# Post-norm attention and gated MLP over eight sequences: a rebuilt setup, three-unit rounds in the first chunk, and split statistics for the last rows

## The chip, the cores and the metric

The kernel runs on the 8 cores of one Trainium2 chip. Each core takes one of the 8 sequences and they exchange nothing. The time is the device time of the slowest core in microseconds (us).

## The reference

For each sequence `x` (4096 x 1024, float32):

```
q, k, v = x @ Wq.T + bq, x @ Wk.T + bk, x @ Wv.T + bv          # 64 wide each
S_t     = sigmoid(decay)[:, None] * S_{t-1} + outer(v_t, k_t)  # 64 x 64
o_t     = S_t @ q_t
a       = layernorm(x + (x + o @ Wo.T + bo))
g, u    = a @ wg.T, a @ wu.T                                   # wg, wu, wd: int32 / 127, 3072 hidden
out     = layernorm(a + (silu(g) * u) @ wd.T)
```

## The kernel before

**Chunks and phases.** A core works through 8 chunks of 512 rows (4 row groups of 128). Each chunk has two phases; a phase has gate/up blocks (`gu_step`, L351 is its matmul) for half of the hidden width and then down rounds (`dn_step`, L397). The matrix products use a Strassen-like scheme of 7 products (`PROD`) on sums of quarter matrices. Each operand is a high half and a low half (`x1H`/`x1L`, `hH`/`hL`): ScalarE casts the high one, GpSimd or VectorE subtracts it to get the low one. While chunk c is in its blocks, the projections, the decayed scan and the first layernorm of chunk c+1 are threaded in at fixed steps. The order of work on each of the five engines is written out by hand; semaphores join them, and each engine takes its list strictly in order.

**Setup (chunk 0).** Nothing can be threaded in front of chunk 0, so its attention part runs by itself. SyncE issues the loads of `wqkvT` and of the 8 transposed tiles of x (`load_xs`, L1100); ScalarE casts them (L470), GpSimd takes the low halves (`x_lo`, L1001), TensorE forms q, k, v in PSUM banks 6 and 7 (L246 to L248). VectorE builds the powers of the decay (L841 to L859) and adds the bias (L626). Scores, scan and states follow (L256 to L282). Then, per row group, in the order `XORD` = 2, 0, 3, 1: TensorE projects into banks 6 and 7 (`proj`, L296, L297), VectorE adds twice the row and takes the statistics (`res1`, L680 to L686), GpSimd forms 1/sqrt(var+eps) (`rstd`, L991, L995), VectorE normalises (`ln1`, L691), TensorE transposes (`x1t`, L305) into banks 4 and 5, ScalarE copies out (`y_copy`, L493). A half of the chunk's columns has the quarter sums (`x1_sum`, L710 to L721), the casts (`x1_hi`, L503) and the low halves (`x1_lo`, L1008 on GpSimd, L728 on VectorE).

**Weights in chunk 0.** The int32 weights come as 36 units of 1 MB in HBM, 6 buffers of which lie in SBUF. GpSimd's queue loads a unit as 512 KB of f16 (`load_unit`, L975), VectorE forms three sums and a difference of its quarters (`unit`, L735 to L748), SyncE's queue writes the 7 quarters back to HBM (`write_unit`, L1113, 896 KB), and later chunks load those. The units are handled in pairs: 18 stages, each a gu block (2 units) or a down round (2 units, 14 steps of 4 matmuls). `load_pair`, on GpSimd at step 1 of the stage after, waits for the end of the stage that used the buffers. VectorE sums a pair at steps 6 and 10 of the stage ahead; units 0 to 3 are summed in the setup, 0 and 1 ahead of `res1`, 2 and 3 after the last `x1_lo`. SyncE takes its list in order: `write_unit` 0 to 3, which wait for those sums, then the first `load_xs` of chunk 1 (L1105). ScalarE casts that tile in block 0, ahead of the first silu (L541). A step of a down round ends in one VectorE addition into the row (`dn`, L825).

**The end.** The last chunk's last down round has 14 steps. VectorE takes the statistics of row group 2 before step 12, those of 3, 0 and 1 after step 13 (L696, L698), GpSimd forms the factors, VectorE normalises all four (L953), and GpSimd's queue stores them (L966) and waits for the landings (L1093).

## Time and profile before

| | us |
|---|---|
| median of 3 runs (2041.51 to 2140.94) | 2042.27 |
| the profiled execution | 2042.88 |
| its span on the slowest core (core 1) | 2041.3 |
| spans of the 8 cores | 2034.1 to 2041.3 |
| TensorE busy in the span | 1934.1 (95%) |
| VectorE, ScalarE, GpSimd busy | 1164.6, 633.7, 500.5 |
| mean granted TensorE clock, cores 0 to 7 | 0.976 to 0.979 |

A matmul of 256 columns occupies TensorE for about half as long at the full clock as at half clock, so a stretch has to be read with its granted clock. A row that names an idle time gives it in brackets with the event that ended it. TensorE is busy nearly throughout; what the rows of interest show lies in the first 364 us (setup and chunk 0) and in the last 23 us.

### The profile page before, as it was taken

Reading aid. Unit: us, or ns where it says so; the run is one execution under the profiler, and the core shown is the slowest. Engines: PE = TensorE matmul, PEld = TensorE weight load, DVE = VectorE, ACT = ScalarE, POOL = GpSimd, SP = SyncE. Lnnn points to the kernel's source line nnn. Section 1 sums busy time; section 2 is a strip of 40 time slices with the busy share of each in tenths; the row PEclk is TensorE's granted clock in tenths of the full one; section 3 lists DMA queues with packets and bytes.
Section 4 is the critical chain, followed back from the end, with each engine's and each line's share of the span. In section 5 each row is a group of like instructions: output and inputs, shape, how many; then the busy total and the mean of one; then the engine's idle time right before and its main releaser. Section 6 shows DMA issues by size and latency. Waiting matters only on the chain.

```text
span 2041.3 us, 42079 instructions; the slowest of 8 cores (2034.1 to 2041.3 us)
## 1 busy us (share of the span) xinstructions
PE 1934.1 (95%) x14887; PEld 1453.6 (71%) x14887; DVE 1164.6 (57%) x1993; ACT 633.7 (31%) x1189; POOL 500.5 (25%) x531
## 2 busy tenths in 40 slices
PE   4399988999999999999999999999999999999995
PEld 3277674886859678695868868596786958677782
DVE  6568889553655555554655536655565546554353
ACT  2243243331333223331343313332243313423230
POOL 3353144220143101430123201431014301231011
PEclk7699999999999999999999999999999999999998
DMA  8369987773537535483544735375354734446422
GB/s 187 102 155 203 206 204 169 224 240 114 176 119 222 186 115 171 135 253 125 173 138 157 241 109 177 122 222 186 122 171 135 244 133 161 147 139 201 130 98 104
DMA packets 113475, 337.62 MB, mean 165 GB/s; under 512 B 9557, under 2 KB 41814, under 8 KB 113272
## 3 DMA queue, kind: packets, MB, share of 16 engines
q1 hardware_dynamic: 98808, 282.37, 43.1%
q0 software_dynamic: 14464, 52.57, 11.6%
q8 instruction: 124, 2.03, 0.4%
q14 instruction: 79, 0.65, 0.1%
HBM read 303.97 MB, written 49.81 MB: 173 GB/s over the span
## 4 chain that ended last, share of the span: by engine, by line
PE 89%; DVE 5%; issue 3%; DMA 2%; ACT 1%; POOL 0%; DVEq 0%; SPq 0%; ACTq 0%; POOLq 0%
PE pb L351 55%; PE pb L397 27%; PE pb L305 1%; DMA xs<-xT 1%; PE pb L246 1%; PE pb L248 1%; PE pb L247 1%; DVE xt L825 1%; PE pb L297 1%; PE pb L296 1%; DMA ws<-xT 1%; DVE st L684 0%; DVE xt L680 0%; PE pb L264 0%; PE pb L282 0%
## 5 line engine op out<-in xcount | busy, mean ns | idle before, releaser
L351 PE MATMUL pb<-x1H,wreg 128*128 128x256 f16 x5376 | 1183.8, 273 | 28.8 <-ACT ws L517 20.4
L351 PE MATMUL pb<-x1L,wreg 128*128 128x256 bf16 x5376 | 1183.6, 273 | 0.0
L351 PEld LDWEIGHTS pb<-x1H,wreg 128*128 128x128 f16 x5376 | 526.8, 98 | 99.5 <-issue 32.8
L351 PEld LDWEIGHTS pb<-x1L,wreg 128*128 128x128 f16 x5376 | 526.7, 98 | 65.2
L397 PE MATMUL pb<-wreg,hH 128*128 128x512 f16 x1344 | 510.5, 380 | 12.8 <-DVE xt L825 11.6
L397 PE MATMUL pb<-wreg,hL 128*128 128x512 f16 x1344 | 510.3, 380 | 0.0
L1012 POOL TENSOR_TENSOR hL<-ws,hH 128x512 bf16<-128x512 f32 (+1 forms) x210 | 207.0, 995 | 988.7 <-ACT hH L533 988.5
L825 DVE SCALAR_TENSOR_TENSOR xt<-pb,xt 128x512 f32<-128x512 f32 x280 | 188.3, 688 | 258.7 <-PE pb L397 255.9
L533 ACT CAST hH<-ws 128x512 f16<-128x512 f32 (+1 forms) x378 | 211.4, 573 | 239.5 <-DVE ws L798 139.7
L397 PEld LDWEIGHTS pb<-wreg,hH 128*128 128x128 f16 x1344 | 131.6, 98 | 176.4 <-issue 27.5
L397 PEld LDWEIGHTS pb<-wreg,hL 128*128 128x128 bf16 x1344 | 131.7, 98 | 149.6 <-issue 1.1
L517 ACT COPY ws<-pb 128x512 f32<-128x512 f32 (+1 forms) x162 | 86.7, 535 | 438.9 <-PE pb L351 438.5
L766 DVE TENSOR_TENSOR ws<-pb,ws 128x512 f32<-128x512 f32 (+1 forms) x108 | 67.3, 631 | 207.8 <-ACT ws L517 163.6
L1008 POOL TENSOR_TENSOR x1L<-ws,x1H 128x512 bf16<-128x512 f32 x106 | 136.4, 1318 | 143.9 <-ACT x1H L503 143.7
L1001 POOL TENSOR_TENSOR xl<-xs,xh 128x512 bf16<-128x512 f32 x56 | 66.3, 1183 | 213.8 <-ACT xh L470 213.6
L785 DVE TENSOR_TENSOR ws<-pb,ws 128x512 f32<-128x512 f32 (+1 forms) x108 | 67.7, 631 | 84.1 <-PE pb L351 83.8
L810 DVE TENSOR_TENSOR hL<-ws,hH 128x512 bf16<-128x512 f32 x168 | 107.6, 696 | 4.1 <-ACT hH L533 3.7
L756 DVE TENSOR_TENSOR ws<-pb,ws 128x512 f32<-128x512 f32 (+1 forms) x108 | 64.5, 625 | 62.0 <-PE pb L351 57.7
L503 ACT CAST x1H<-ws 128x512 f16<-128x512 f32 x112 | 64.0, 621 | 76.1 <-DVE ws L721 29.2
L526 ACT COPY ws<-pb 128x512 f32<-128x512 f32 (+1 forms) x108 | 58.3, 540 | 56.7 <-PE pb L351 56.3
L680 DVE SCALAR_TENSOR_TENSOR xt<-xt,pb 128x512 f32<-128x512 f32 x64 | 41.0, 682 | 47.4 <-PE pb L297 47.4
L779 DVE SCALAR_TENSOR_TENSOR ws<-pb,ws 128x512 f32<-128x512 f32 (+1 forms) x54 | 34.1, 631 | 58.8 <-PE pb L351 48.0
(128 smaller groups left out, 1459.0 us busy)
## 6 DMA issues: line engine op xcount, KB each, us to landing
wreg<-wgu_s SPq DMA_DIRECT2D x294, 512.0 KB, 3.5
wreg<-wdn_s SPq DMA_DIRECT2D x98, 768.0 KB, 4.3
wgu_s<-wreg SPq DMA_DIRECT2D x24, 896.0 KB, 9.5
xt<-x POOLq DMA_DIRECT2D x32, 512.0 KB, 6.7
out<-xt POOLq DMA_DIRECT2D x32, 512.0 KB, 6.8
xs<-xT SPq DMA_DIRECT2D x56, 256.0 KB, 4.7
wreg<-wguT POOLq DMA_DIRECT2D x24, 512.0 KB, 10.5
wdn_s<-wreg SPq DMA_DIRECT2D x12, 896.0 KB, 10.2
```

Source lines behind the costliest of these rows:

```text
L351: ins = e.matmul(bank[:, uu * 256:(uu + 1) * 256], wreg[:, wb[uu] + ku * 128:wb[uu] + ku * 128 + 128], xsrc[:, off:off + 256], start=(OPEN ...
L397: ins = e.matmul(bank[:, :], hsrc[:, off:off + 128], wreg[:, wo:wo + 512], start=(OPENS[m] and kt == kts[0] and xi == 0), stop=(kt == kts[ ...
L517: e.copy(WS({0: E1G, 4: R1G, 8: R2G}[k], w), PB[0][:, 0:w]).then_inc(a_cp, 1)
L533: e.copy(HT(hH, p, J, u), WS(HSRC(b, p), width(u))).then_inc(a_hi, 1)
L756: e.tensor_tensor(buf, PB[k][:, 0:w], buf, ALU.add).then_inc(v_c, 1)
L766: e.tensor_tensor(buf, PB[k - 5][:, 0:w], buf, ALU.add).then_inc(v_c, 1)
L785: e.tensor_tensor(buf, PB[k - 8][:, 0:w], buf, ALU.add).then_inc(v_c, 1)
L810: e.tensor_tensor(HT(hL, p, J, u), WS(HSRC(b, p), width(u)), HT(hH, p, J, u), ALU.subtract).then_inc(v_lo, 1)
L825: e.scalar_tensor_tensor(dst, PB[DBANK[BANK[m]][s]][:, :], float(QSC / HSC), dst, ALU.mult, ALU.add).then_inc(v_dn, 1)
L1001: e.tensor_tensor(XL(n, kt), XS(n, kt), XH(n, kt), ALU.subtract).then_inc(g_xl, 1)
L1008: e.tensor_tensor(XC(x1L, p, hf), Y(y, hf), XC(x1H, p, hf), ALU.subtract).then_inc(g_xc, 1)
L1012: e.tensor_tensor(HT(hL, p, J, u), WS(HSRC(b, p), width(u)), HT(hH, p, J, u), ALU.subtract).then_inc(g_lo, 1)
```

## The change

**Setup.** The x tiles come ahead of the first weight units in the queues, and `wqkvT` in two halves with a semaphore each. The low halves of the x tiles are shared between GpSimd (even) and VectorE (odd). The decay is loaded one value to a partition and its powers take one instruction instead of two each, between the other VectorE work. Units 0 and 1 are summed on GpSimd, 2 and 3 in block 0. The row groups go in order 0 to 3 and each has two PSUM banks of its own (0 to 7). GpSimd forms a bias `nb` beside the factor, and ScalarE normalises the rows (`ln1_0`). The casts and low halves of x1 have a new order (`XHI0`, `XLO0_G`, `XLO0_V`), and for the second half of the columns they are taken partly inside block 0, whose temporaries move to other tiles for that. SyncE issues the first two x tiles of chunk 1 ahead of the unit writes.

**First chunk.** A phase has two down rounds of three units instead of three of two (16 stages, `STAGE`). A stage's units are reloaded at its own last step (`reload`). Units are summed at the steps of `SUMS`. The 8 ring loads of chunk 1 are issued 5 after the first round of the last phase and 3 after the second.

**Last rows.** The statistics are taken by halves as the steps finish them, VectorE normalises row groups 2 and 0, ScalarE 3 and 1, and SyncE's queue stores them.

```diff
+STAGE = []
+for _ph in range(2):
+    STAGE += [[_ph * 18 + 2 * _j, _ph * 18 + 2 * _j + 1] for _j in range(6)]
+    STAGE += [[_ph * 18 + 12 + 3 * _r + _i for _i in range(3)] for _r in range(2)]
...
+    if _round and not _after:
+        SUMS[_q - 1, 6], SUMS[_q - 1, 10], SUMS[_q, 1] = _us
+    elif _round:
+        SUMS[_q - 1, 4], SUMS[_q - 1, 11], SUMS[_q, 1] = _us
+    elif _q == 9:
+        SUMS[_q - 1, 6], SUMS[_q - 1, 13] = _us
+    else:
+        SUMS[_q - 1, 6], SUMS[_q - 1, 10] = _us
...
-NB0, ND0 = 12, 6 * 14
-XORD = (2, 0, 3, 1)
+NB0, ND0 = 12, 4 * 14
+XORD = lambda n: (2, 0, 3, 1) if n > 0 else (0, 1, 2, 3)
+XHI0 = ((0, 2), (0, 1), (1, 2), (1, 1), (0, 3), (0, 6), (0, 5), (0, 7), (0, 4),
+        (1, 6), (1, 5), (1, 7), (1, 4), (1, 3))
+XLO0_G = ((0, 2), (0, 1), (1, 2), (1, 1), (0, 3), (0, 7), (0, 4), (1, 4), (1, 3))
+XLO0_V = ((0, 6), (0, 5), (1, 6), (1, 5), (1, 7))
...
             if c == 0:
-                return [((ph * 3 + j) * 14, (2 * j, 2 * j + 1), j) for j in range(3)]
+                return [((ph * 2 + j) * 14, (3 * j, 3 * j + 1, 3 * j + 2), j) for j in range(2)]
...
 # TensorE
             for i in range(NSUB):
-                proj(0, i)
-                if i > 0:
-                    x1t(0, i - 1, 4)
-            x1t(0, NSUB - 1, 4)
+                proj(0, i, 2 * i)
+            for i in range(NSUB):
+                x1t(0, i, 2 * i)
...
 # ScalarE
+            def ln1_0(i):
+                e.wait_ge(g_rs1, i + 1)
+                e.activation(xrow(0, i), xrow(0, i), AF.Identity, bias=nb[:, i:i + 1],
+                             scale=sd1[:, i:i + 1]).then_inc(a_ap1, 1)
...
+            ao_hi0(0)
+            ao_hi0(1)
+            ln1_0(0)
+            y_copy(0, 0, 0)
+            ln1_0(1)
+            x1_hi0(0, 2)
+            x1_hi0(0, 1)
+            y_copy(0, 1, 2)
+            ln1_0(2)
+            x1_hi0(1, 2)
+            x1_hi0(1, 1)
+            y_copy(0, 2, 4)
+            ln1_0(3)
+            for p in (3, 6, 5, 7, 4):
+                x1_hi0(0, p)
+            y_copy(0, 3, 6)
...
+                            if b == 0 and k < 5:
+                                for p in {0: (), 1: (6, 5), 2: (7,), 3: (4,), 4: (3,)}[k]:
+                                    x1_hi0(1, p)
...
+            ln2_last(NCH - 1, 3, 2)
+            ln2_last(NCH - 1, 1, 4)
...
 # VectorE
+            def power(k):
+                w = 1 << k
+                settle()
+                step(e.tensor_scalar(dp[:, w:2 * w], dp[:, 0:w], dp[:, w - 1:w], dsm[:, 192:193],
+                                     ALU.mult, ALU.mult))
+                if k < 7:
+                    step(e.tensor_scalar(dm[:, w:2 * w], dm[:, 0:w], dm[:, w - 1:w], dsm[:, 193:194],
+                                         ALU.mult, ALU.mult))
...
+            e.tensor_tensor(wo2[0:64, :], wo_s[0:64, :], wo1[0:64, :], ALU.subtract)
+            at(0)
...
+            def last_rows(c, base, i):
+                if i in (3, 9, 11, 12, 13):
+                    e.wait_ge(v_dn, base + i + 1)
+                if i == 3:
+                    bnh(c, 0, 0)
+                    bnh(c, 1, 0)
+                if i == 9:
+                    bnh(c, 2, 1)
+                    bnh(c, 3, 1)
+                if i == 11:
+                    for s in (2, 3):
+                        bnh(c, s, 0)
+                        bna(s)
+                if i == 12:
+                    bnh(c, 0, 1)
+                    bna(0)
+                    ln2_last(c, 2, 1)
+                if i == 13:
+                    bnh(c, 1, 1)
+                    bna(1)
+                    ln2_last(c, 0, 3)
...
 # GpSimd
-                    load_unit(2 * pair)
-                    load_unit(2 * pair + 1)
+            def reload(q):
+                ph, j = q // 8, q % 8
+                if STAGE[q][0] + NUB < len(UNITS):
+                    if j < 6:
+                        e.wait_ge(p_st, (ph * 6 + j + 1) * 14)
+                    else:
+                        e.wait_ge(p_dn, (ph * 2 + j - 6 + 1) * 14)
+                    for U in STAGE[q]:
+                        if U + NUB < len(UNITS):
+                            load_unit(U + NUB)
...
+            x_lo(0, 0)
+            x_lo(0, 2)
+            x_lo(0, 4)
+            load_x(0, 0)
             load_unit(0)
-            for kt in range(ND):
-                x_lo(0, kt)
+            x_lo(0, 6)
+            load_x(0, 1)
             load_unit(1)
-            for i in range(NSUB):
-                load_x(0, XORD[i])
+            for i in range(2, NSUB):
+                load_x(0, i)
             for U in range(2, NUB):
                 load_unit(U)
+            for U in range(2):
+                unit(U)
             for i in range(NSUB):
-                s = XORD[i]
-                rstd(v_mv1, i + 1, sd1, mv1, s, s + 1, g_rs1)
-            for hf in range(2):
-                for part in range(2):
-                    x1_lo(0, hf, part)
+                rstd_nb(v_mv1, i + 1, sd1, mv1, i, g_rs1)
+                if i % 2 == 1:
+                    x1_lo0(i // 2, 2)
+                    x1_lo0(i // 2, 1)
+            for hf, p in XLO0_G[4:]:
+                x1_lo0(hf, p)
...
             for j, s in enumerate((2, 3, 0, 1)):
-                rstd(v_mv2, (NCH - 1) * NSUB + j + 1, sd2, mv2, s, s + 1, g_rs2)
-            for j, s in enumerate((2, 3, 0, 1)):
-                store(NCH - 1, s, j)
+                rstd_nb(v_mv2, (NCH - 1) * NSUB + j + 1, sd2, mv2, s, g_rs2)
...
 # SyncE
+            if NCH > 1:
+                load_xs(1, 0)
+                load_xs(1, 1)
-            for U in range(4):
+            for U in range(2):
                 write_unit(U)
...
+            for s, done, at in ((2, v_ap2, c * NSUB + 1), (3, a_ap2, 1), (0, v_ap2, c * NSUB + 2), (1, a_ap2, 2)):
+                e.wait_ge(done, at)
+                e.dma_start(out=out_h[:, c * NSUB + s, :], in_=xrow(c, s)).then_inc(d_fin[s], 16)
```

## Rows read from the trace of the kernel before

**Rows 1.** Stretches: length, busy time of TensorE, its weight loads, VectorE, ScalarE, GpSimd; clock, DMA.
```profile
41.00:82.00 41.00, 14.91 (x48) 8.28 (x48) 27.61 (x42) 11.10 (x20) 12.68 (x15) 0.54 0.34 82
82.00:115.00 33.00, 16.35 (x116) 13.00 (x117) 10.93 (x21) 8.08 (x18) 9.49 (x11) 0.70 0.56 148
115.00:186.00 71.00, 70.99 (x669) 63.46 (x667) 59.44 (x121) 33.39 (x93) 36.95 (x52) 1.00 0.93 190
186.00:230.00 44.00, 39.96 (x196) 18.12 (x195) 39.75 (x86) 2.69 (x6) 6.44 (x11) 1.00 1.01 212
230.00:314.00 84.00, 78.35 (x688) 66.07 (x687) 68.91 (x153) 33.71 (x97) 35.07 (x51) 1.00 0.89 200
314.00:364.00 50.00, 42.28 (x202) 19.86 (x201) 44.78 (x71) 14.11 (x28) 22.42 (x22) 0.97 0.72 182
364.00:2018.20 1654.20, 1651.44 (x12840) 1248.18 (x12838) 880.34 (x1416) 518.04 (x912) 354.95 (x338) 1.00 0.51 164
```

**Rows 2.** Timeline of TensorE in the setup and block 0: start, length, instruction, idle before.
```profile
24.68 0.25 PE L248 MATMUL pb<-wqh,hL 128*128 128x192 bf16 x1
...
41.05 0.59 PE L296 MATMUL pb<-wo,ao 128*128 128x512 bf16 x1 [3.68 <-DVE dsm L877]
...
50.48 1.94 PE L305 MATMUL pb<-idn,xt 128*128 128x128 f32 x8 [4.09 <-DVE xt L691]
...
82.12 0.37 PE L351 MATMUL pb<-x1H,wreg 128*128 128x256 f16 x1 [4.87 <-POOL x1L L1008]
...
107.06 0.37 PE L351 MATMUL pb<-x1H,wreg 128*128 128x256 f16 x1 [16.53 <-ACT ws L517]
```

**Rows 3.** The chain of work that ended last, at block 0: start, length, what.
```profile
90.41 13.83 DMA xs<-xT
```

**Rows 4.** Timeline of ScalarE in the setup.
```profile
13.61 0.62 ACT L470 CAST hL<-ws 128x512 bf16<-128x512 f32 x1 [3.40 <-DMA ws<-xT]
...
21.62 1.05 ACT L571 CAST wo<-xt 128x1024 bf16<-128x1024 f32 x1 [0.58 <-DMA xt<-wo_pad]
...
52.51 1.07 ACT L493 COPY ws<-pb 128x512 f32<-128x512 f32 x2 [12.26 <-PE pb L305]
```

**Rows 5.** Timeline of VectorE in the setup.
```profile
26.67 1.15 DVE L626 TENSOR_TENSOR qkv<-pb,bqb 128x192 f32<-128x192 f32 x4
...
43.69 1.28 DVE L680 SCALAR_TENSOR_TENSOR xt<-xt,pb 128x512 f32<-128x512 f32 x2
...
46.64 1.28 DVE L680 SCALAR_TENSOR_TENSOR xt<-xt,pb 128x512 f32<-128x512 f32 x2
...
78.52 0.69 DVE L710 TENSOR_TENSOR ws<-ws 128x512 f32<-128x512 f32 x1 [3.23 <-ACT ws L493]
...
80.89 1.64 DVE L715 TENSOR_TENSOR ws<-ws 128x512 f32<-128x512 f32 x1
```

**Rows 6.** Groups of GpSimd by shape over the span: busy, mean ns, idle before.
```profile
L1008 POOL TENSOR_TENSOR x1L<-ws,x1H 128x512 bf16<-128x512 f32 x106 | 136.4, 1318 | 143.9 <-ACT x1H L503 143.7 <-issue 0.2
...
L995 POOL TENSOR_TENSOR sd<-sd,nhalf 128x1 f32<-128x1 f32 x8 | 5.2, 653 | 1.2
L991 POOL TENSOR_SCALAR sd<-mv 128x1 f32<-128x1 f32 x8 | 3.4, 423 | 73.3 <-DVE mv L698 39.7 <-DVE mv L686 33.6
```

**Rows 7.** Waits from 107 to 364 us: total, times, longest.
```profile
PE pb L397 <- DVE xt L825: 11.6, 10, 4.3
```

**Rows 8.** DMA issues on the page: count, KB each, median us to landing.
```profile
wgu_s<-wreg SPq DMA_DIRECT2D x24, 896.0 KB, 9.5
...
wreg<-wguT POOLq DMA_DIRECT2D x24, 512.0 KB, 10.5
```

**Rows 9.** Timeline of VectorE after the last matmul.
```profile
2018.98 1.27 DVE L696 BATCH_NORM_STATS2 st<-xt 128x6 f32<-128x512 f32 x2
```

**Rows 10.** The chain at its end: its last piece.
```profile
2027.26 0.53 POOL out L966
```

**Rows 11.** Stretch at the end, columns as in rows 1.
```profile
2032.60:2041.30 8.70, 0.00 (x0) 0.00 (x0) 0.00 (x0) 0.00 (x0) 0.00 (x0) 0.50 0.00 0
```

More of the change, by code:

```diff
@@ L508, in cp @@
                 c0 = chunk_begun(b)
-                if c0 is not None:
+                if c0 is not None and (c0 > 0 or k >= 8):
                     xlo_done(e, c0, 1, {0: 3, 1: 1, 4: 3, 5: 5, 8: 6, 9: 7}[k])
@@ L668, in ao, with ao_0, res1 @@
                 ins.then_inc(v_ao, 1)
+            def ao_0():
+                e.wait_ge(p_i2, 1)
+                settle()
+                step(e.tensor_tensor(stt[:, 0:64], tsum[:, 192:256], rowC[:, :], ALU.mult))
+                for s in range(NSUB):
+                    ins = e.tensor_tensor(aoF[:, s * 128:(s + 1) * 128], PB[7][0:64, s * 128:(s + 1) * 128],
+                                          d0t[:, :], ALU.mult)
+                    if s % 2 == 1:
+                        ins.then_inc(v_ao, 1)
+                for hf in range(2):
+                    t = slice(hf * 256, (hf + 1) * 256)
+                    e.wait_ge(a_aoh, 2 * hf + 1)
+                    e.wait_ge(v_ao, hf + 1)
+                    e.tensor_tensor(ao1[64:128, t], aoF[:, t], ao1[0:64, t], ALU.subtract).then_inc(v_al, 1)
             def ao_lo(n):
-                e.wait_ge(a_aoh, 2 * n + 1)
-                e.wait_ge(v_ao, n + 1)
+                e.wait_ge(a_aoh, 2 * n + 3)
+                e.wait_ge(v_ao, n + 2)
                 e.tensor_tensor(ao1[64:128, :], aoF[:, :], ao1[0:64, :], ALU.subtract).then_inc(v_al, 1)
-            def res1(n, i):
-                s = XORD[i]
+            def res1(n, i, bank=6):
+                s = XORD(n)[i]
                 e.wait_ge(p_pr, n * NSUB + i + 1)
@@ L838, in vector_program @@
+            e.tensor_tensor(wql[:, 768:1536], wq_s[:, 768:1536], wqh[:, 768:1536],
+                            ALU.subtract).then_inc(v_wl, 1)
+            power(2)
+            power(3)
+            x_lo(3)
+            power(4)
+            x_lo(5)
+            power(5)
+            x_lo(7)
+            power(6)
+            power(7)
+            settle()
+            e.tensor_copy(d0t[:, :], dp[:, 0:128]).then_inc(v_set, 1)
             e.wait_ge(p_set, 1)
-            step(e.tensor_copy(dsm[:, 192:193], PB[0][0:64, 0:1]))
+            step(e.tensor_copy(bqkv[:, :], PB[1][:, 0:192]))
@@ L881, in vector_program @@
-            for i in range(1, NSUB):
-                res1(0, i)
-                ln1(0, i - 1)
-            ln1(0, NSUB - 1)
-            for hf in range(2):
-                for j in range(4):
-                    x1_sum(0, hf, j)
-                x1_lo(hf)
-            for U in range(2, 4):
-                unit(U)
+            for i in range(NSUB):
+                res1(0, i, 2 * i)
+            for j in range(3):
+                x1_sum(0, 0, j)
+            x1_lo0(0, 6)
+            x1_lo0(0, 5)
@@ L895, in vector_program @@
                     for b, J, u, j in bs:
-                        pair = ph * 9 + j
                         for k in range(14):
                             gu(b, J, u, k)
+                            if b == 0 and k == 1:
+                                x1_lo0(1, 6)
+                            if b == 0 and k == 2:
+                                x1_lo0(1, 5)
+                                x1_sum(0, 1, 2)
+                            if b == 0 and k == 3:
+                                x1_lo0(1, 7)
+                                x1_sum(0, 1, 3)
                             if c > 0 and j > 0 and k in (0, 1):
@@ L901, in vector_program @@
                                     lo(b - 1, bs[j - 1][1], bs[j - 1][2], p)
-                            if c == 0 and pair > 0 and k in (6, 10):
-                                unit(2 * (pair + 1) + (k - 6) // 4)
+                            if c == 0 and (ph * 8 + j, k) in SUMS:
+                                unit(SUMS[ph * 8 + j, k])
                             g = g_slots(c, j, k)[1]
@@ L927, in vector_program @@
                                     lo(bs[-1][0], bs[-1][1], bs[-1][2], p)
-                            if c == NCH - 1 and ph == 1 and i == 12 and j == len(rounds(c, ph)) - 1:
-                                e.wait_ge(v_dn, base + 12)
-                                stat2(c, 2)
                             dn(c, ph, base, j, i)
-                            if c == 0 and pair + 1 < NPAIR and i in (6, 10):
-                                unit(2 * (pair + 1) + (i - 6) // 4)
+                            if c == NCH - 1 and ph == 1 and j == len(rounds(c, ph)) - 1:
+                                last_rows(c, base, i)
+                            if c == 0 and (ph * 8 + 6 + j, i) in SUMS:
+                                unit(SUMS[ph * 8 + 6 + j, i])
                             ds = d_slot(c, j, i)
```

411 lines of the change are left out of this document (233 added, 178 removed).

## The prediction

> **What bounds the kernel now.** I read the busy time by stretches first, because a mean over the span would hide where TensorE stands still. From 364 us to its last matmul at 2018.2 TensorE is busy for 1651.4 of 1654.2 us [rows 1]. The change touches nothing there, so no more than the first 364 us and the last 23 us can move. In those the reader should see five kinds of stretch. From 41 to 82 us TensorE works for 14.9 of 41 us at a granted clock of 0.54; from 82 to 115 us for 16.4 of 33 us. From 115 to 186 us it has no hole: five gu blocks in 71 us, 14.2 us each. The down rounds of the two phases have 4.0 us (186 to 230) and 7.7 us (314 to 364) without a matmul, the second phase's blocks 5.7 us (230 to 314) [rows 1]. From 2018.2 [rows 1] to the end of the span TensorE does nothing, 23.1 us.
>
> Then I asked the timeline and the chain what ends the idle time. The first projection starts at 41.05, the first gate matmul at 82.12, and at 107.06 comes one that waited 16.5 us for a copy by ScalarE [rows 2]. ScalarE itself was held by the first x tile of chunk 1, which the chain shows as 13.8 us of DMA from 90.41 on [rows 3]: SyncE reaches that load only behind the writes of units 2 and 3. So 41 us to the first projection, 41 us to block 0 and 33 us for a block that elsewhere takes 14.2 are latency chains, and in the down rounds TensorE waits for VectorE's additions [rows 7].
>
> **The change part by part**, each against the profiled execution (2042.9 us, span 2041.3; the median is 2042.3, so the same).
>
> *Up to the first projection.* The last matmul for q, k and v of chunk 0 starts at 24.68 [rows 2]. The second x tile was cast only at 13.61, after ScalarE had idled 3.4 us for it [rows 4]. Now the first unit's load comes behind those tiles and TensorE starts after half of the weights; I take 4 us off (between 0.5, if TensorE stays at half clock to its end and becomes the bound, and 6). The constants' copies between that matmul's end and VectorE's bias add (24.93 to 26.67 [rows 2, 5]) move ahead of it: 1.7 us off. Halving the scan output's casts gives 1 us. Against that, one wo subtraction now stands ahead of the scores' masking: 0.7 us. And GpSimd sums units 0 and 1 while VectorE scales v, masks and forms the states. That form of GpSimd instruction has no row; the nearest is a subtraction of as many elements, 1.32 us [rows 6], so 8 of them are 10.5 us. VectorE's 512-element addition took 0.69 us alone and 1.64 us where GpSimd ran subtractions [rows 5], so each of its some 8 two-operand instructions on this chain may pay 0 to 0.95 us: 0 to 7.6; I take 1, as the units land late and many VectorE operands lie in PSUM. Sum: 5 us off (between +2.5 and -9).
>
> The Trainium skill, in "SBUF — State Buffer", section "SBUF: two separate sides", says that GpSimd and a VectorE instruction with two SBUF inputs take a shared port pair as an exclusive lock, so that one of them stands still for the other's whole instruction. By it the upper end would be the value, and the forecast 6 to 7 us later.
>
> *From the projection to block 0.* Before, the four row groups share two banks and go round TensorE, VectorE, GpSimd, VectorE, TensorE one after another: 41.1 us [rows 2]. Now the projections run through (about 1.7 us for the first) and VectorE turns out a row group every 2.95 us (43.69 to 46.64 [rows 5]). Behind each stands GpSimd's factor and bias (0.42 + 0.65 + 0.42, with hand-overs 1.5 to 2.1 [rows 6]), ScalarE's normalising (its 128 x 1024 cast took 1.05 [rows 4]), 1.94 us of transposes [rows 2] and 1.07 us of copies [rows 4]. Row 0 leaves at 1.7 + 2.95 + 2.1 + 1.05 + 1.94 + 1.07 + 0.6 for hand-overs = 11.4 us. Row 1 follows 4.3 us later, since ScalarE normalises it only after row 0's copies. Row 2 waits for GpSimd, which takes two low halves (2.6) and row 1's factor first: copies out at about 22. Row 3 is normalised behind them and transposed by 25.5, and TensorE then enters block 0; operands of its first four steps lie ready by then. 41.1 - 25.5 = 15.6 us off; between 8 (the low halves and sums at the slower rate throughout) and 20 (row 3 not held up).
>
> *Block 0.* 16.5 us of wait go with the earlier x tile of chunk 1: it now stands ahead of every unit write. What is late next: the second half's sums, casts and low halves, taken inside the block. ScalarE's fourth row copy, two sums (0.7 to 1.6 each), a cast and a low half lie ahead of step 4, which leaves a hole of about 3 us; steps 8 to 10 wait about 2 us more for the next ones. The sums of units 2 and 3 fall beside it on VectorE. 14.2 + 5 = 19 us against 33 from 82 to 115 [rows 1]: 14 us off (8 to 17). So block 0 ends near 80.5 instead of 115: 34.5 us in these three parts.
>
> *Down rounds of three units.* In the rounds VectorE is busy for 39.8 of 44 and 44.8 of 50 us, and a step cannot open a bank before VectorE has added it to the row [rows 1, 7]. A phase now has 28 additions in place of 42 and the same 168 matmuls; a step lasts six matmuls instead of four, so VectorE is no longer behind. Of the 4.0 and 7.7 us of holes I take 3.5 and 5 (0 to 4 and 1 to 7.7: in the second phase VectorE's quarter sums and GpSimd's low halves remain). The 5.7 us of the second phase's blocks stay: row statistics of the next chunk make those.
>
> *DMA of chunk 0.* Nothing is saved here, and its cover shrinks. A gu stage moves two loads and two writes, 2 x (512 + 896) KB = 2.88 MB [rows 8], in 14.2 us: 203 GB/s, while the DMA was 0.93 to 1.01 busy from 115 to 230 us [rows 1]. Before, four x rows of chunk 1 (2.1 MB) and two writes (1.8 MB) went in the pause from 85 to 107; now they come beside the loads of units 6 to 9. 3.9 MB at 203 GB/s are 19 us of DMA. Before, loads were asked for a stage and six steps ahead of their sum, some 20 us, and landed in 10.5 [rows 8]: about 10 us of slack, to which the earlier `reload` adds some 3. I take 3 us of stall on VectorE (0 to 12). GpSimd's subtractions behind `reload` come 1.1 us later per stage: hidden, as TensorE needs them in the down rounds. The ring load split as 5 and 3 costs nothing: the first five hold TensorE for 17 us.
>
> *The end.* VectorE ends the last addition at 2018.98 [rows 9]. Then half a row's statistics (0.64), their merge (0.2), GpSimd's factor and bias (1.9) put GpSimd's last work at about 2021.8, ScalarE's normalising at 2022.9, and a store from there, at no more than the 5.3 us that the last one took behind three others (2027.26 to 2032.6 [rows 10, 11]), lands by 2028.2. Behind the landing before lie 8.7 us in which nothing runs [rows 11], and the chain ends on GpSimd [rows 10]. If this stretch follows GpSimd's last instruction, the end is 2021.8 + 8.7 = 2030.5; if it follows the last landing, 2036.9; if it goes, 2028.2. I take the first, since GpSimd is what it stands behind: 10.5 us off (4.4 to 13).
>
> **Sum:** -34.5 - 3.5 - 5 + 3 - 10.5 = -50.5; 2042.9 - 50.5 = 1992.4, say 1992.
>
> **Rivals.** *DMA becomes the bound of chunk 0.* For: it is full in the rows of 115 to 230. Against: from 230 on it is at 0.89 and 0.72 [rows 1], so arrears are made up. The upper price, 12 us instead of 3, and a lost gain in the rounds (3) give 2004. *GpSimd's unit sums hold up VectorE* all through the scan and also the first row groups: +7.6 - 1 and 2 more, 2001. *Half of the setup's gain does not come*, because row groups queue for ScalarE, which now has the normalising, casts and copies, some 20 us of them: 17 us less, 2009. It is against this that ScalarE was idle for 30 of 41 us there [rows 1]. *Slower than before.* Three units are asked for at once, at a round's end, and two of the sums stand on VectorE ahead of the additions that free the banks. If each of the 15 stages behind block 0 had to wait for its units by more than 51/15 = 3.4 us, the whole gain would be lost; that is a stage of 17.6 us, or 164 GB/s. At 150 GB/s a stage takes 19.2 us, 75 us in all, and the time is 2067. The row from 186 to 230, which moves the same kind of traffic at 212 GB/s [rows 1], speaks against it.
>
> **Numbers.** Forecast 0.65, DMA 0.13, unit sums 0.10, half the setup 0.09, slower 0.03. Two per cent, which is what a measurement here tells from no change, is 2001.4. The forecast's own bounds lie nearly all under it, the DMA rival falls on both sides, the unit sums lie on the line. Faster by over 2%: 0.65 + 0.04 + 0.07 + 0.02 = 0.78; slower 0.03; the rest, 0.19, within. Range 1979 to 2008: below, with every part some way to its better bound; above, both the DMA and the unit-sum rivals and the edge of the third.
>
> **What would show it.** Setup: the first projection near 36, the first gate matmul near 61.5, block 0's end near 80.5, no wait of ScalarE for the x tile of chunk 1. Rounds: hardly a wait of a down step for VectorE, two rounds of about 19 us each. DMA: VectorE's unit sums starting at their step; if they start at a landing, the first rival holds. End: 12 us from the last matmul to the end of the span. It would be wrong if block 0 ended after 90, or the chunk after it lost over 10 us to units that land late.

## The result, and the profile after

The changed kernel takes 2012.3 to 2017.3 us (median of the undisturbed runs 2014.2) against 2042.2 before: a ratio of 0.987, interval 0.984 to 0.989. That is 28 us or 1.3% less, inside the two per cent that were called no change. The forecast was 1992 with a range to 2008 and 0.78 for a gain of over 2%; the time lies above the range. Only undisturbed runs are compared, here and below: in some executions one die, and in the longer ones of e2 and e4 four cores, ran at a lower clock, so that of e4's profile only the stages to 338 us are read.

The profiled execution took 2012.3 us, its span 2010.4 on core 6 (1997.6 to 2010.4 over the cores; before 2034.1 to 2041.3). The first view is again that of stretches, core 6, now cut at the events that the prediction named: first projection, first gate matmul, end of block 0, end of block 5, end of the first phase's rounds, end of the second phase's blocks, entry of chunk 1, last matmul. Columns are those of [rows 1].

```profile
39.30:62.00 22.70, 11.25 (x48) 7.38 (x47) 13.59 (x24) 11.93 (x18) 10.02 (x17) 0.65 0.46 117
62.00:82.00 20.00, 15.59 (x125) 12.56 (x124) 16.10 (x24) 10.21 (x22) 9.86 (x12) 0.90 0.14 36
82.00:162.50 80.50, 73.05 (x659) 63.81 (x656) 53.65 (x123) 34.04 (x95) 39.05 (x53) 0.96 0.97 232
162.50:204.60 42.10, 39.49 (x193) 18.17 (x193) 33.03 (x73) 2.69 (x6) 6.44 (x11) 1.00 0.77 181
204.60:289.60 85.00, 78.39 (x685) 66.18 (x688) 67.28 (x151) 33.44 (x96) 35.83 (x51) 1.00 0.97 205
289.60:339.00 49.40, 42.76 (x203) 20.64 (x202) 38.91 (x59) 14.55 (x29) 22.88 (x22) 0.93 0.69 187
339.00:1998.00 1659.00, 1651.78 (x12817) 1249.02 (x12839) 884.08 (x1423) 517.68 (x912) 358.45 (x342) 1.00 0.49 163
1998.00:2010.40 12.40, 0.02 (x1) 0.00 (x0) 2.47 (x5) 2.48 (x2) 2.80 (x7) 0.63 0.42 169
```

The third line is the one to see. Five blocks that had no hole in 71 us before now take 80.5, with TensorE busy for 73.05 of it and the clock at 0.96. The seventh shows that the untouched chunks have 7.2 us without a matmul where 2.8 stood.

The same cuts from the start times of TensorE's matmuls, in every kernel of this study (median of the 8 cores, us; rest is from the entry of chunk 1 to the last matmul, tail from there to the end of the span). Which core is the slowest changes from run to run, so the stages are compared by medians:

| kernel | to projection | to gate | block 0 | blocks 1-5 | rounds, phase 1 | blocks, phase 2 | rounds, phase 2 | rest | tail | time |
|---|---|---|---|---|---|---|---|---|---|---|
| before | 41.1 | 40.9 | 30.5 | 69.9 | 43.9 | 84.1 | 50.1 | 1653.0 | 23.1 | 2042.2 |
| after | 39.5 | 23.4 | 20.1 | 79.5 | 42.1 | 85.0 | 49.0 | 1653.0 | 12.4 | 2012.3 to 2017.3 |
| e1, rows late | 39.1 | 23.4 | 19.3 | 71.9 | 42.1 | 87.3 | 48.9 | 1653.6 | 12.4 | 2008.8 |
| e2, tile 3 first | 39.3 | 23.4 | 20.1 | 76.4 | 42.1 | 85.0 | 49.0 | 1654.2 | 12.4 | 2011.1, 2033.6 |
| e3, third sum early | 39.6 | 23.4 | 20.1 | 80.1 | 41.2 | 85.0 | 45.0 | 1654.8 | 12.4 | 2007.4, 2010.7 |
| e4, sums on VectorE | 36.1 | 23.9 | 20.1 | 80.3 | 42.1 | 85.4 | 50.2 | - | 12.7 | 2009.9, 2034.5 |
| e5, next tiles first | 39.8 | 23.4 | 20.1 | 80.8 | 42.1 | 85.0 | 48.9 | 1653.1 | 12.4 | 2013.0 |
| e6, stores on GpSimd | 40.3 | 23.5 | 20.1 | 79.5 | 42.1 | 85.0 | 48.7 | 1659.9 | 20.5 | 2026.2 |
| e7, before + tiles | 41.4 | 40.9 | 17.8 | 69.9 | 45.3 | 84.1 | 50.1 | 1654.5 | 23.1 | 2032.2 |
| c1, e1 to e5 | 36.7 | 23.9 | 19.3 | 74.6 | 41.2 | 86.8 | 45.0 | 1655.8 | 12.7 | 2001.2 to 2003.2 |
| c2, c1 without e2 | 36.5 | 23.9 | 19.3 | 73.6 | 41.2 | 87.1 | 45.1 | 1653.8 | 12.7 | 1999.5, 2001.9 |
| c3, c2 without e4 | 39.0 | 23.4 | 19.3 | 73.2 | 41.2 | 86.5 | 44.2 | 1653.1 | 12.4 | 2000.4 to 2006.0 |

**Where blocks 1 to 5 stand still.** The chain of waits on core 6 has the piece that [rows 3] showed for block 0, three tiles further on and longer:

```profile
83.14 19.88 DMA xs<-xT
```

ScalarE's timeline has its end, and SyncE's its start (columns as in [rows 4]; SPq is SyncE issuing transfers):

```profile
103.15 0.62 ACT L539 CAST xh<-xs 128x512 bf16<-128x512 f32 x1 [5.95 <-DMA xs<-xT]
```

```profile
80.86 0.34 SPq L1308 DMA_DIRECT2D xs<-xT  x1
81.30 1.68 SPq L1316 DMA_DIRECT2D wgu_s<-wreg  x2
83.14 13.62 SPq L1308 DMA_DIRECT2D xs<-xT  x2
96.85 3.34 SPq L1316 DMA_DIRECT2D wgu_s<-wreg  x2
```

The reader is to see that the change moved tiles 0 and 1 ahead of the unit writes, and that tile 3, counted from 0 (the first of the pair at `83.14`; the expectations call it the third), still stands behind the writes of units 2 and 3. The pair took SyncE 13.62 us to issue, 11.22 of them for tile 3 alone; it landed 19.88 us after its issue began, and ScalarE, which takes its list in order, held back the copies from PSUM behind it. TensorE's clock then adds to it. The next fence is stretches again, core 6:

```profile
101.70:107.60 5.90, 0.02 (x1) 0.00 (x0) 2.73 (x5) 2.42 (x7) 3.62 (x5) 0.93 1.05 307
107.60:113.60 6.00, 5.95 (x29) 4.13 (x30) 3.36 (x8) 2.77 (x8) 3.74 (x6) 0.50 0.95 168
321.80:328.60 6.80, 5.19 (x13) 1.87 (x14) 5.09 (x7) 1.24 (x2) 3.38 (x3) 0.50 0.64 169
352.50:356.00 3.50, 3.50 (x20) 2.51 (x18) 2.98 (x7) 1.26 (x3) 2.04 (x2) 0.51 0.52 121
```

TensorE did nothing for 5.9 us, and worked the next 6.0 us at 1.2 GHz instead of 2.4: 29 matmuls where the ten microseconds before the hole have 96, so some 3 us more. Core 1, which stood still for 3.0 of the 15 us from 100 to 115, kept the full clock there, and its five blocks took 74.7 us. The same follows the two other long holes on core 6, in the second phase's rounds and at the entry of chunk 1.

**The rounds.** Waits of 289 to 340 us (total, times, longest), then VectorE's and GpSimd's timelines there:

```profile
PE pb L467 <- DVE wreg L870: 6.6, 2, 5.1
```

```profile
317.99 5.17 DVE L870 TENSOR_TENSOR wreg<-wreg 128x512 f16<-128x512 f16 x4
```

```profile
312.33 10.54 POOL L1207 TENSOR_TENSOR x1L<-ws,x1H 128x512 bf16<-128x512 f32 x8 [1.19 <-ACT x1H L598]
```

L867 to L870 are the sums of a unit. No long wait of a down step is for VectorE's addition into the row any more, as in [rows 7]; it is for the third unit's sums, which `SUMS` puts at step 1 of the round while TensorE needs them from step 4. They took 5.17 us, and 1.61 elsewhere on the same core (at 183.49).

**The entry of chunk 1**, core 6, ScalarE and then SyncE:

```profile
350.02 0.62 ACT L539 CAST xh<-xs 128x512 bf16<-128x512 f32 x1 [8.34 <-DMA xs<-xT]
```

```profile
324.05 4.24 SPq L1331 DMA_DIRECT2D wreg<-wgu_s  x5
...
339.33 1.37 SPq L1331 DMA_DIRECT2D wreg<-wgu_s  x3
340.85 1.88 SPq L1308 DMA_DIRECT2D xs<-xT  x2
```

The x tiles of chunk 2 stand behind all 8 ring loads, and the last three of these behind SyncE's wait for the end of the phase's second round: from 328.3 to 339.1 it issues nothing. The kernel before has the tiles behind its last ring load and the last round too, and ScalarE waits there for the same tile, 3.9 to 6.7 us on its eight cores where the changed kernel has 5.4 to 8.3.

**The end.** The stretch of core 6 from the end of GpSimd's last work on, in which ScalarE's last normalising and the last stores still run:

```profile
2002.10:2010.40 8.30, 0.00 (x0) 0.00 (x0) 0.00 (x0) 1.17 (x1) 0.00 (x0) 0.50 0.28 112
```

The trace has one closing instruction of GpSimd there, a DRAIN of 8.06 us from 2002.10 on. In the kernel before it took 8.39 us and began at 2032.71, behind the last landing.

### The profile page after: what moved, and what is told of

Its sections match the earlier page's. It is cut to its first block, busy times and chain, and to the rows that moved or that the text cites. A ratio compares the mean times of both kernels' runs of the same rounds, so it can differ in the third digit from the quotient of the medians.

```text
span 2010.4 us, 41943 instructions; the slowest of 8 cores (1997.6 to 2010.4 us)
## 1 busy us (share of the span) xinstructions
PE 1931.5 (96%) x14857; PEld 1454.3 (72%) x14886; DVE 1133.9 (56%) x1939; ACT 640.0 (32%) x1198; POOL 508.3 (25%) x540
## 4 chain that ended last, share of the span: by engine, by line
PE 90%; DVE 3%; issue 2%; DMA 2%; ACT 1%; POOL 1%; SPq 0%; DVEq 0%; ACTq 0%; POOLq 0%
PE pb L421 55%; PE pb L467 28%; DMA xs<-xT 1%; PE pb L375 1%; PE pb L310 1%; PE pb L312 1%; PE pb L311 1%; PE pb L364 1%; DVE wreg L870 1%; DMA xt<-wqkvT 0%; PE pb L328 0%; DVE xt L956 0%; PE pb L346 0%; PE pb L363 0%; PE pb L340 0%
## 5 line engine op out<-in xcount | busy, mean ns | idle before, releaser
L956 DVE SCALAR_TENSOR_TENSOR xt<-pb,xt 128x512 f32<-128x512 f32 x252 | 172.0, 689 | 267.3 <-PE pb L467 266.2
L1207 POOL TENSOR_TENSOR x1L<-ws,x1H 128x512 bf16<-128x512 f32 x98 | 125.2, 1311 | 136.6 <-ACT x1H L598 136.6
L912 DVE TENSOR_TENSOR ws<-pb,ws 128x512 f32<-128x512 f32 (+1 forms) x106 | 66.9, 635 | 83.6 <-PE pb L421 83.4
L598 ACT CAST x1H<-ws 128x512 f16<-128x512 f32 x98 | 56.0, 621 | 64.5 <-DVE ws L857 26.8
L870 DVE TENSOR_TENSOR wreg<-wreg 128x512 f16<-128x512 f16 x136 | 67.7, 538 | 3.6
L636 ACT ACTIVATE ws<-ws 128x512 f32<-128x512 f32 (+1 forms) x53 | 31.1, 586 | 119.5 <-DVE ws L883 119.5
```

The costliest lines, as they stand in the source:

```text
L870: ins = e.tensor_tensor(o, x0, x1, op)
L912: e.tensor_tensor(buf, PB[k - 8][:, 0:w], buf, ALU.add).then_inc(v_c, 1)
L956: e.scalar_tensor_tensor(dst, PB[DBANK[BANK[m]][s]][:, :], float(QSC / HSC), dst, ALU.mult, ALU.add).then_inc(v_dn, 1)
L1207: e.tensor_tensor(XC(x1L, p, hf), Y(y, hf), XC(x1H, p, hf), ALU.subtract).then_inc(g_xc, 1)
```

## The experiments

The theories, as the expectations name them. **A**: the four row loads of chunk 1 (2.1 MB, asked for at once in block 0) fill the DMA while tile 3 and the unit writes are under way. **C**: the order on SyncE's queue alone. **B**: DMA as a whole bounds chunk 0, so that what one stage saves another gives back. **D**: the third unit's sums stand too near to their use. **E**: VectorE as a whole bounds the rounds. **F**: GpSimd's sums of units 0 and 1 hold up VectorE in the scan. **H**: the chunk entry waits for x tiles behind the ring loads. **K**: the last 8 us follow GpSimd's last instruction. **L**: what the earlier x tiles give alone. Line numbers of the experiments differ by a few from the changed kernel's.

**e1: the rows of chunk 1 are asked for after the first phase's first round**

```diff
-                for s in range(NSUB):
-                    load_x(1, s)
...
+                                if ph == 0 and j == 0 and NCH > 1:
...
+                                    for s in range(NSUB):
+                                        load_x(1, s)
```

> The changed kernel with the four row loads of chunk 1 (2.1 MB) asked for after the first down round of phase 0 instead of at the end of the setup. Theory A (the stretch of blocks 1 to 5 grew from 70.0 to 80.5 us because these rows fill the DMA just when the third x tile of chunk 1 and the writes of units 2 and 3 are under way, and ScalarE stands in order before that tile): blocks 1 to 5 take 71 to 75 us on the slowest core, the third tile lands by 95, time 6 to 10 us less than the changed kernel. Rival B (the DMA as a whole is the bound of chunk 0, so that what moves out of these blocks comes back in the rounds): blocks 1 to 5 shorter, the rounds and phase 1 longer by as much, time within 3 us. Rival C (the queue's order alone holds the tile): no change, 80 us.

Blocks 1 to 5: 79.5 to 71.9 us by the medians; on two cores 75.4 and 76.1, the latter over the 71 to 75 that A gave the slowest core. On core 0, one of the best, the stretch reads

```profile
82.50:154.00 71.50, 70.58 (x657) 62.41 (x656) 55.23 (x124) 33.51 (x95) 40.57 (x55) 1.00 1.03 237
```

with the DMA just as full (1.03 against 0.97) and hardly a hole in TensorE. So a full DMA alone does not stop TensorE; what is late in it does. Tile 3 took SyncE 0.66 us to issue there and landed at 90.1. The cores of the changed kernel point the same way: where the last row landed some 4 us into block 1 (cores 1, 3 and 5), the five blocks took 74.7 to 76.3 us; on core 2, 10 us into it, 83.4. A has most of the loss, then, and not all: 2 us over the 69.9 of before stay.

Of the 7.6 us, 2.3 come back in the second phase's blocks (85.0 to 87.3). The chunk entry is 3.8 us earlier by its own medians (333.8 against 337.6), and the time 5.4 us under the changed kernel's median, where A asked for 6 to 10. What comes back can be read on core 1, GpSimd and then VectorE:

```profile
225.13 0.55 POOL L1145 DMA_DIRECT2D wreg<-wguT  x1 [4.85 <-DMA wgu_s<-wreg]
225.69 4.43 POOL L1211 TENSOR_TENSOR hL<-ws,hH 128x256 bf16<-128x256 f32 x7
```

```profile
226.92 3.49 DVE L916 SCALAR_TENSOR_TENSOR ws<-ws 128x256 f32<-128x256 f32 x1 [0.53 <-ACT ws L654]
```

The rows now lie beside the next unit writes, one of which landed 27.3 us after its issue began at 197.27 (10.0 for the same write in the changed kernel). GpSimd waits in order for that landing before it loads the next unit, then makes seven low halves in a row, and a VectorE instruction on SBUF operands took 3.49 us beside them, against 0.59 in the changed kernel (core 6, 234.60); TensorE stood still for 2.2 us behind it. All 32 cores of the four profiles with this edit (e1, c1, c2, c3) have VectorE instructions of 2.1 to 5.0 us in the second phase's blocks, and one of 64 in the other eight. To that extent B holds: the bytes moved out of one stage hold up another engine in the next.

**e2: tile 3 ahead of the writes of units 2 and 3**

```diff
-                        if g % 4 == 0 and 4 <= g < 4 * (ND - 1):
+                        if g % 4 == 0 and 4 <= g < 4 * (ND - 1) and g != 8:
                             load_xs(1, g // 4 + 1)
+                    if q == 0:
+                        load_xs(1, 3)
```

> The changed kernel with the third further x tile of chunk 1 (tile 3) issued by SyncE ahead of the writes of units 2 and 3 instead of behind them. Rival C (SyncE's queue is worked off in order, so 1.8 MB of unit writes stand before that tile): the tile lands near 90 instead of 103, ScalarE's wait of 5.9 us for it goes, blocks 1 to 5 take 70 to 74 us, time 7 to 10 us less. Theory A (the row loads of chunk 1 fill the DMA): the tile still lands after 96 and at least half of the stall stays, blocks 1 to 5 at 75 us or more.

76.4, so 3.1 of the 9.6 us, and only on some cores (73.9 to 82.5). On core 2, the slowest, SyncE and ScalarE show why:

```profile
99.13 2.04 SPq L1308 DMA_DIRECT2D xs<-xT  x1
```

```profile
97.03 0.61 ACT L539 CAST xh<-xs 128x512 bf16<-128x512 f32 x1
105.92 0.61 ACT L539 CAST xh<-xs 128x512 bf16<-128x512 f32 x1
123.08 0.62 ACT L539 CAST xh<-xs 128x512 bf16<-128x512 f32 x1 [8.94 <-DMA xs<-xT]
```

Tile 3 came in time (it landed at 87.2); ScalarE then waited 8.94 us for tile 5, the load at 99.13, which landed 23.8 us after its issue began. C by itself falls: the order moves the wait on. That A's bytes alone keep it is not shown, as c1 below has the same wait with the rows moved too.

**e3: the third unit's sums three steps earlier, ahead of the round**

```diff
-        SUMS[_q - 1, 6], SUMS[_q - 1, 10], SUMS[_q, 1] = _us
+        SUMS[_q - 1, 6], SUMS[_q - 1, 9], SUMS[_q - 1, 12] = _us
...
-        SUMS[_q - 1, 4], SUMS[_q - 1, 11], SUMS[_q, 1] = _us
+        SUMS[_q - 1, 4], SUMS[_q - 1, 8], SUMS[_q - 1, 12] = _us
```

> The changed kernel with the sum of a round's third unit at step 12 of the stage before instead of at step 1 of the round itself (the second unit moves to step 9 or 8). Theory D (the round loses its gain because VectorE makes the third unit's sum next to its use at step 4, in the second phase slowed to 5.2 us by GpSimd's low halves): the down rounds of phase 1 take 43 to 45 us instead of 49.3, those of phase 0 about 40.5 instead of 42.1, the half-clock stretch near 322 goes, time 5 to 8 us less. Rival E (VectorE as a whole, or the x1 transposes, bound these rounds): both within 1 us of the changed kernel.

The rounds take 41.2 and 45.0 us instead of 42.1 and 49.0. The sums are as slow as they were; VectorE's timeline has them now as

```profile
312.54 5.07 DVE L870 TENSOR_TENSOR wreg<-wreg 128x512 f16<-128x512 f16 x4
```

but nobody waits: on core 6 TensorE no longer has a wait for L870 in 289 to 336 us, and its granted clock is 1.00 from 312 to 330. D holds, and E falls, since VectorE does the same work.

**e4: units 0 and 1 summed on VectorE, behind the additions of the four row groups**

```diff
 # GpSimd
-            for U in range(2):
-                unit(U)
...
 # VectorE
             for i in range(NSUB):
                 res1(0, i, 2 * i)
+            for U in range(2):
+                unit(U)
```

> The changed kernel with the sums of units 0 and 1 on VectorE, after the four row groups' statistics, instead of on GpSimd beside the scan. Theory F (GpSimd's 11.2 us of sums hold up VectorE's two-operand instructions of the scan): the first projection starts at 36 to 37 instead of 39.3, the first gate matmul 2 to 3 us earlier, time 2 to 3 us less. Rival G (the scan is late for other reasons, the sums cost it nothing): the first projection stays within 0.7 us.

The first projection moves from 39.5 to 36.1. VectorE's timeline of the scan shows the price addition by addition. First the changed kernel, then e4, both on core 6:

```profile
29.25 0.21 DVE L770 TENSOR_TENSOR tsum<-stt,pb 64x64 f32<-64x64 f32 x1 [1.32 <-PE pb L335]
29.57 0.72 DVE L773 TENSOR_TENSOR stt<-tsum,rowC 64x64 f32<-64x64 f32 x1
30.39 0.21 DVE L770 TENSOR_TENSOR tsum<-stt,pb 64x64 f32<-64x64 f32 x1
30.71 0.87 DVE L773 TENSOR_TENSOR stt<-tsum,rowC 64x64 f32<-64x64 f32 x1
...
33.10 1.76 DVE L1053 TENSOR_TENSOR wo<-xt,wo 1x1024 bf16<-1x1024 f32 x1
```

```profile
29.04 0.21 DVE L767 TENSOR_TENSOR tsum<-stt,pb 64x64 f32<-64x64 f32 x1 [1.31 <-PE pb L332]
29.35 0.22 DVE L770 TENSOR_TENSOR stt<-tsum,rowC 64x64 f32<-64x64 f32 x1
...
31.19 1.22 DVE L1050 TENSOR_TENSOR wo<-xt,wo 1x1024 bf16<-1x1024 f32 x1
```

What GpSimd did meanwhile in the changed kernel, from its timeline (the duration of all 8):

```profile
25.95 11.21 POOL L1189 TENSOR_TENSOR wreg<-wreg 128x512 f16<-128x512 f16 x8 [3.79 <-DMA wreg<-wguT]
```

An addition with both operands in SBUF took 0.72 to 0.94 us instead of 0.22; the same with one operand in PSUM took 0.21 either way. Five such instructions lost 0.50 to 0.72 us each (the four `stt` and the last `wo`), 2.9 us in all, and on this core VectorE ends the scan 2.6 us earlier (35.47 against 38.09). F holds at the projection. The Trainium skill, "SBUF — State Buffer", section "SBUF: two separate sides", says that the shared port pair is a lock and not a split bandwidth, and that only a VectorE instruction with two SBUF inputs (or in a two-port mode) competes for it. The trace agrees in which instructions pay and not in the price: none paid a whole GpSimd instruction (1.40) here, and the one of e1 above was held through several. By that rule the prediction had the projection 6 to 7 us later; it lost 3.4.

Whether the 3.4 us last is not settled. The chunk entry is at 338.0 us against 337.6 by the medians, as B has it, but one profile of either has cores 6 to 11 us apart there, and the other execution, 2009.9, is 4.3 us under the changed kernel's median, as if all of it lasted.

**e5: x tiles of chunk 2 behind the first 5 ring loads**

```diff
                     for r in rs:
                         load_gu(r)
+                    if j == 0 and NCH > 2:
+                        load_xs(2, 0)
+                        load_xs(2, 1)
...
-                            if g == 0:
+                            if g == 0 and c > 1:
                                 load_xs(n, 0)
                                 load_xs(n, 1)
```

> The changed kernel with the first two x tiles of chunk 2 issued ahead of the last three ring loads of chunk 0 instead of behind them. Theory H (some cores lose 3 to 7 us at the entry of chunk 1 because ScalarE stands in order before that tile, which stands behind 1.5 MB of ring loads): the stretch from the first gate matmul of chunk 1 to the last matmul is 1652 to 1654 us on every core, where the changed kernel had 1651.9 to 1659.1; the slowest core gains up to 5 us. Rival (these cores differ for a reason outside the kernel's order): the spread stays at 3 us or more.

SyncE issues those tiles at 324.05 on core 6 instead of 340.85, and ScalarE's wait for them is gone:

```profile
320.56 3.34 SPq L1331 DMA_DIRECT2D wreg<-wgu_s  x5
324.05 0.82 SPq L1308 DMA_DIRECT2D xs<-xT  x2
```

The first blocks of chunk 1 take 82.9 us on every core, as in every later chunk; in the changed kernel 83.5 to 84.7 on seven cores and 88.2 on core 6. H holds for that stage. The time did not follow (2013.0): on two cores the first phase's rounds took 45 us instead of 42, and rest still spreads from 1651.6 to 1656.6, more than the 3 us that the rival named. What spreads rest behind the first blocks of chunk 1 is something else, not found here.

**e6: the last four stores back on GpSimd's queue**

```diff
 # SyncE
-            c = NCH - 1
-            for s, done, at in ((2, v_ap2, c * NSUB + 1), (3, a_ap2, 1), (0, v_ap2, c * NSUB + 2), (1, a_ap2, 2)):
-                e.wait_ge(done, at)
-                e.dma_start(out=out_h[:, c * NSUB + s, :], in_=xrow(c, s)).then_inc(d_fin[s], 16)
...
 # GpSimd, behind the last rstd_nb: the same lines
```

> The changed kernel with the last four stores issued and awaited by GpSimd again instead of SyncE; statistics and normalising as changed. Theory K (the 8.7 us in which nothing runs follow GpSimd's last instruction, so stores on SyncE's queue lie beside them): from the last matmul to the end 16 to 19 us instead of 12.4. Rival (the stretch follows the last landing, or the gain of the end is all from the earlier statistics): 12 to 14 us.

Stretches of core 4 after its last matmul: the last rows, the landings, and then nothing.

```profile
2003.80:2010.20 6.40, 0.00 (x0) 0.00 (x0) 2.44 (x5) 2.48 (x2) 5.01 (x11) 0.79 0.17 69
2010.20:2015.60 5.40, 0.00 (x0) 0.00 (x0) 0.00 (x0) 0.00 (x0) 0.00 (x0) 0.50 0.78 306
2015.60:2024.30 8.70, 0.00 (x0) 0.00 (x0) 0.00 (x0) 0.00 (x0) 0.00 (x0) 0.50 0.00 0
```

The tail is 20.5 us, 1.5 above what was expected at most, since GpSimd took 2.2 us for the four issues and then waited for the landings. The stretch of 8.7 us [rows 11] stands behind the landings again; in the changed kernel it ran beside them. K holds: of the 10.7 us gained at the end, 8.1 come from the queue of the stores and not from the statistics by halves. Rest is longer in this execution as well, 1659.9 us against 1653.0; the edit does not touch it, and that is not explained.

**e7: the kernel before, with only the first two x tiles of chunk 1 ahead of the unit writes**

```diff
+            if NCH > 1:
+                load_xs(1, 0)
+                load_xs(1, 1)
             for U in range(4):
                 write_unit(U)
...
-                        if g == 0:
-                            load_xs(1, 0)
-                            load_xs(1, 1)
```

> The kernel before with one edit: the first two x tiles of chunk 1 are issued ahead of the unit writes, as in the changed kernel. Theory L (16.5 us of block 0 hang on that order alone, but the writes of units 2 and 3 and the row loads then fall into block 1): block 0 takes 16 to 19 us instead of 30.5, blocks 1 to 5 take 73 to 78 instead of 69.9, time 2030 to 2036. Rival (the DMA takes nothing back): blocks 1 to 5 at 70 and the time at 2026 to 2029.

Block 0 goes from 30.5 to 17.8 us and blocks 1 to 5 stay at 69.9: L's give-back falls. The rows are asked for some 3 us into block 0 there and have landed on every core before block 1 begins (on core 1 at 93.8, block 1 at 101.8); in the changed kernel the last one lands 4 to 10 us into block 1. Something small comes back: the first phase's rounds take 45.3 us instead of 43.9, and the time, 2032.2, is L's and not the 2026 to 2029 of the rival. Two moved loads give 10 us or so of the changed kernel's 28.

**c1, c2, c3: the edits together.** c1 is e1 to e5; c2 leaves out e2; c3 leaves out e2 and e4.

> The changed kernel with five edits at once: row loads of chunk 1 after the first down round, its third further tile ahead of the unit writes, each round's third sum in the stage before, units 0 and 1 summed on VectorE, and the first tiles of chunk 2 ahead of the last ring loads. If the losses are separate (theories A, D, F and H), their stretches add up: projection at 36, block 0 from 59.5 to 79, blocks 1 to 5 72, down rounds 41 and 45, the second phase's blocks 86, the rest 1653, end 12.4, so a span near 1988 to 1992 and a time of 1990 to 1994. Rival B (what one edit saves, the DMA of chunk 0 takes back in a later stretch): 2000 to 2006, with the blocks of either phase longer than in the runs of single edits.

> All edits but one: x rows of chunk 1 after the first round, third unit's sum three steps earlier, units 0 and 1 summed on VectorE behind the first row group's additions, first x tiles of chunk 2 ahead of the ring's second units; the third x tile of chunk 1 stays behind the writes of units 2 and 3. Theory M (the order on SyncE's queue only moves the wait): with the third tile put first, tiles 4 and 5 were the ones that landed late, at 118, and blocks 1 to 5 took 74.6 us; with the order of the changed kernel they take 72 to 73 us, as where the rows alone were moved (71.9), and the median span is 1995 to 1996, the time 1997 to 2000. Rival B (DMA as a whole bounds chunk 0, and what one stage saves another gives back): blocks 1 to 5 stay at 74 to 76, the time at 2001 to 2003.

> The same without the move of the unit sums: units 0 and 1 stay on GpSimd. If the 3.4 us that VectorE gained before the first projection reach the end, this is 2.5 to 3.5 us slower than the kernel with that move: 2000 to 2003. Rival B: the later stages have 3 us more of DMA time, so the two are within 1 us of each other.

c1 takes 2001.2 to 2003.2 (ratio to before 0.979, interval 0.977 to 0.981), c2 1999.5 and 2001.9, c3 2000.4 to 2006.0 (0.980, 0.978 to 0.981). All three beat both kernels, by 12 us and 42 us or so; among them nothing can be told apart. The separate gains do not add up to 1990: in c1, on core 7, tile 5 is now the late one,

```profile
118.00 0.62 ACT L536 CAST xh<-xs 128x512 bf16<-128x512 f32 x1 [6.59 <-DMA xs<-xT]
```

and blocks 1 to 5 take 74.6 us in c1, 73.6 in c2, 73.2 in c3. M, the theory that c2's expectation names, is too sure of itself: with the old queue order core 6 of c2 still waits 4.67 us for a tile at 117.30. On the unit sums c2 and c3 leave the question of e4 open. The projection is 2.5 us earlier in c2, and the chunk entry lies at 327.7 and 327.6, as B has it; the times have c2 earlier by 2.6 us (medians 2000.7 and 2003.3), as its rival has it. Neither gap stands clear of the spread of cores and runs.

## Why the prediction was wrong, step by step

Core 6 after against core 1 before, spans 2010.4 and 2041.3, as the prediction cut them:

| step | predicted | measured | off |
|---|---|---|---|
| setup and block 0, to the end of block 0 | -34.5 | -33.7 | +0.8 |
| DMA of chunk 0 (blocks 1 to 5) | +3 | +10.5 | +7.5 |
| rounds, first phase | -3.5 | -1.8 | +1.7 |
| blocks, second phase | 0 | +0.9 | +0.9 |
| rounds, second phase | -5 | -0.8 | +4.2 |
| chunks 1 to 7 (entry of chunk 1) | 0 | +4.7 | +4.7 |
| end | -10.5 | -10.7 | -0.2 |
| sum | -50.5 | -30.9 | +19.6 |

By the medians of the stages the first line is -29.5, that of the blocks +9.6 and that of the chunks 0; core 1 before had the longest block 0 of its kernel, 33.6 us.

**Setup.** The sum came out right, in part by luck. The projection came at 39.5 by the median and not 36: the contention with GpSimd's unit sums, taken at 1 us, was 3.4 (e4); the GpSimd sum, taken as the 1.32 us of [rows 6], took 1.40. From there to the gate matmul it took 23.4 us by the median, 17.5 less than before instead of 15.6, which made up for part of that. (The first projection on core 6 has no record; its cut at 39.30 is some 0.8 us late.) The bounds that the prediction gave up to the projection, +2.5 and -9, do not follow from its terms, which add up to +5.1 and -8. Block 0 took 20.0 us (forecast 19), with holes of 2.5 and 1.3 us. Rivals "unit sums" and "half the setup" therefore did not decide: the first was right about its place and wrong about its end, as the row groups behind it made part of it up.

**DMA.** This is the step that failed by most, and by its mechanism, not only its size. The prediction counted the bytes (2.1 MB of rows and 1.8 MB of writes beside the loads, 19 us of DMA) and then asked only whether VectorE's unit sums would wait. It took ScalarE's wait for an x tile to be gone, because two tiles went ahead of the writes. Those two did; tile 3 did not, and the hole of [rows 2] came back at 101.7: ScalarE waited 5.95 us for it, TensorE stood still for 5.9 and lost some 3 more to its clock. With the rows out of the way (e1) the five blocks take 71.9 us instead of 79.5. The list under "what would show it" named this very sign, no wait of ScalarE for an x tile. The bound of 12 us held the 10.5, and the rival "DMA becomes the bound of chunk 0", given 0.13, came closest. The argument against it, that arrears are made up from 230 us on, was of no use: a stall in block 1 is not given back by idle DMA later.

**Rounds.** VectorE's additions are no longer what the steps wait for, as forecast. The step left out what `SUMS` shows: the third unit's sum sits at step 1 of the round for a use at step 4, and in the second phase beside 10.5 us of GpSimd low halves, at 1.3 us instead of 0.4 an instruction. The prediction named those low halves and put them in the remaining 2.7 us. With the sums three steps earlier (e3) the rounds give 2.7 and 5.1 us by the medians, against the 3.5 and 5 forecast. The sign of two rounds of about 19 us each was off by itself: the forecast's own 40.5 and 45 us a phase make 20 and 22.5.

**Chunk 1.** "The ring load split as 5 and 3 costs nothing: the first five hold TensorE for 17 us" looked at TensorE's own operands only, and the x tiles of chunk 2 lie behind the last loads. Against the 82.9 us of e5 the first blocks lost 5.3 us on core 6 and 0.6 to 1.8 on the others (before 0 to 1.9). But that the new split did it is not shown: the tiles stand behind the last round in the kernel before too, and e7, which keeps the old split, has two cores at 87.2 and 87.3 us. The +4.7 is that of the slowest core.

**End.** Right in size and in mechanism: 12.4 us against 12, with the silent stretch behind GpSimd's last instruction (2002.1 to 2010.4), as the first of three readings had it. e6 shows it.

Open remain: whether a gain before the projection lasts to the end of chunk 0, how far c2's 73 us could still fall, whether a place for the rows can be found that holds up neither the x tiles nor the unit writes, and why e6's later chunks were longer.

## What to carry to other kernels

When a load is moved ahead in an in-order queue, list every load of the same kind behind it and ask of each what now stands in front: the wait goes to one that was not moved. A bandwidth sum (bytes by rate) says that something will be late, not what; look for the smallest transfer that an engine with a full list waits for, and move bulk with no early reader (here the 2.1 MB of rows) out of its way, and look at what it meets in its new place. And price a gain early in a load-bound chunk at its end, not at its start: of the 7.6 us that the rows' move gave in blocks 1 to 5, 2.3 were lost again in the second phase's blocks.
